# A warm-up of TensorE in three parts, a copy moved by one block, and another order of ScalarE's copies

**Profile.** One profiled execution on the slowest core, in us unless ns is written; L12 is line 12 of the kernel. 1 busy time (PEld: TensorE's weight loads), 2 busy tenths in 40 slices (PEclk: granted clock), 3 DMA queues, 4 the chain that ended last, 5 costly groups with the idle time before them and its releaser, 6 DMA issues.

```text
span 376.2 us, 5494 instructions; the slowest of 8 cores (373.9 to 376.2 us)
## 1 busy us (share of the span) xinstructions
PE 360.1 (96%) x2059; PEld 178.4 (47%) x2059; DVE 274.2 (73%) x556; ACT 169.5 (45%) x228; POOL 75.3 (20%) x139
## 2 busy tenths in 40 slices
PE   6698999999999999999999999999998999999994
PEld 4233444344444444444444445554455757555542
DVE  1476766569988648899988767896568867497684
ACT  3565567533252613565654344423435354342440
POOL 6222322320000004022321121101247323101001
PEclk9699999999999999999999999999999999999998
DMA  6999999990035553667544304014546940000001
GB/s 156 331 297 309 331 321 338 331 338 38 0 106 195 182 169 105 177 173 231 153 106 139 122 28 140 29 36 134 189 148 223 306 144 28 3 0 2 0 3 57
DMA packets 16349, 57.54 MB, mean 153 GB/s; under 512 B 2217, under 2 KB 3009, under 8 KB 13250
## 3 DMA queue, kind: packets, MB, share of 16 engines
q1 hardware_dynamic: 12530, 45.12, 39.0%
q0 software_dynamic: 1344, 7.87, 6.1%
q10 hardware_dynamic: 2448, 4.20, 2.9%
HBM read 52.45 MB, written 4.73 MB: 152 GB/s over the span
## 4 chain that ended last, share of the span: by engine, by line
PE 72%; ACT 8%; DMA 6%; DVE 5%; POOL 5%; issue 3%; SPq 0%; ACTq 0%; POOLq 0%; DVEq 0%
PE psum L1435 37%; PE psum L1535 13%; DMA arena<-in_adj 6%; ACT big L563 5%; PE psum L1468 3%; PE psum L1622 3%; POOL small L481 2%; PE psum L1416 2%; PE psum L1405 2%; PE psum L1660 1%; PE psum L1596 1%; PE psum L1585 1%; PE psum L1674 1%; PE psum L1552 1%; POOL small L480 1%
## 5 line engine op out<-in xcount | busy, mean ns | idle before, releaser
L1435 PE MATMUL psum<-big 128*128 128x512 f16 x744 | 165.4, 379 | 0.0
L1435 PEld LDWEIGHTS psum<-big 128*128 128x128 f16 x744 | 71.9, 98 | 83.1
L1535 PE MATMUL psum<-big 128*128 128x512 f16 x256 | 58.7, 379 | 0.8 <-ACT big L663 0.8
L1416 PE MATMUL psum<-big 128*128 128x512 f16 x210 | 47.9, 380 | 2.1 <-DVE big L790 1.8
L1535 PEld LDWEIGHTS psum<-big 128*128 128x128 f16 x256 | 24.2, 98 | 26.8 <-issue 1.0
L494 POOL TENSOR_SCALAR small<-small 128x1 f32<-128x1 f32 x16 | 11.2, 697 | 118.7 <-DVE small L924 118.7
L1416 PEld LDWEIGHTS psum<-big 128*128 128x128 f16 x210 | 19.5, 98 | 29.7 <-DVE big L790 8.0
L611 ACT ACTIVATE arena<-psum,small 128x512 f32<-128x512 f32 x16 | 11.0, 689 | 47.0 <-PE psum L1468 47.0
L563 ACT ACTIVATE big<-arena 128x2048 f32<-128x2048 f32 x15 | 28.5, 1897 | 2.2 <-DMA arena<-in_adj 2.2
L790 DVE SCALAR_TENSOR_TENSOR big<-arena,small,big 128x512 f16<-128x512 f32 x16 | 12.0, 750 | 20.5 <-ACT big L569 20.5
L575 ACT ACTIVATE big<-arena,small 128x512 f16<-128x512 f32 x16 | 11.5, 722 | 34.0 <-DVE arena L810 26.3
(11 more groups left out here) (258 smaller groups left out, 483.5 us busy)
## 6 DMA issues: line engine op xcount, KB each, us to landing
arena<-in_adj SPq DMA_DIRECT2D x16, 1024.0 KB, 8.8
arena<-in_x SPq DMA_DIRECT2D x16, 256.0 KB, 9.2
x_scratch<-arena ACTq DMA_DIRECT2D x16, 256.0 KB, 4.2
arena<-in_adj SPq DMA_DIRECT2D x3, 512.0 KB, 6.8
arena<-row_scratch SPq DMA_DIRECT2D x1, 1024.0 KB, 11.7
arena<-in_adjT SPq DMA_DIRECT2D x1, 1024.0 KB, 11.9
big<-in_L_w SPq DMA_DIRECT2D x1, 1024.0 KB, 13.6
arena<-in_W_k SPq DMA_DIRECT2D x1, 1024.0 KB, 7.3
```

Of the source, the lines that this page charges most:

```text
L1416: last = pe.matmul(psum[:, j, :], B[:, k, j * P:(j + 1) * P], v1[:, k, h, :], start=(k == 0 and h == 0), stop=(k == T - 1 and h == 1), ski ...
L1435: last = pe.matmul(psum[:, bank(s), :], B[:, k, i * P:(i + 1) * P], v[:, k, h, :], start=(k == first and h == 0), stop=(k == T - 1 and h = ...
L1535: last = pe.matmul(psum[:, bank(THIRD + t), :], b_turned(t, k), v3[:, k, h, :], start=(k == 0 and h == 0), stop=(k == T - 1 and h == 1), s ...
```

**Starting point.**

| | before |
|---|---|
| time, median of 3 runs | 378.58 us (378.37 to 379.09) |
| span of the profiled execution, slowest core | 376.2 us (other cores from 373.9 us) |
| PE busy | 360.1 us, 96% |
| VectorE (DVE) busy | 274.2 us, 73% |
| ScalarE (ACT) busy | 169.5 us, 45% |
| GpSimd (POOL) busy | 75.3 us, 20% |
| chain that ended last | PE 72%, ACT 8%, DMA 6%, DVE 5%, POOL 5% |

**Computes.**

```python
x = _layernorm(x + _L0_gnn_ref(x, adj, adj), axis=-1)   # 1e-8 * ones @ normalised((A + A.T) / 2) @ x
x = _layernorm(x + _L1_gnn_ref(x, adj, pairs, Wq, Wk, bq, bk), axis=-1)  # softmax over scores of pairs, masked by adj's zeros
x = _layernorm(x + _L2_gnn_ref(x, adj, ...), axis=-1)   # adj @ quantised(relu(quantised(x) @ quantised(weight)))
x = _layernorm(x + _L3_gnn_ref(x, adj, W_q, b_q, W_k, b_k, W_v, b_v), axis=-1)  # attention masked by adj, softmax, relu
```

**Change tried.** The warm-up (matmuls of 256 columns whose result isn't read) has now 40, 14 and 17 matmuls; the first part waits for the identity as before, the second for the landing of the first half of block 0 of adj, the third for the pattern of that block. VectorE copies the turned r after the pattern of block 2 instead of after that of block 1, and the sync engine sends it to DRAM one load later. In the third product's first round, ScalarE copies the first half of turned patterns before the high half of x3 instead of after it. The filler's wait for `r_turned`, ahead of block 1 in PE's queue, is as before.

```diff
-WARM_UP = 40
+WARM_UP = (40, 14, 17)
...
-                if n == SLOTS + 2:
+                if n == SLOTS + 3:

                     sp.wait_ge(S("r_turned"), 1)
                     sp.dma_start(rows_dram[0].rearrange("o (k p) -> (o k) p", p=P), r_turned)\
...
                 if m == OWN:
                     xT_out(0)
+                    turned(m + 1, 0)
                     x3_high(1)
-                    turned(m + 1, 0)
                     turned(m + 1, 1)
                     xT_out(m - 1)
...
             for k in range(1, T):
                 b_rows(k)
-                if k == 1:
+                if k == 2:
                     dve.wait_ge(S("r_psum"), 1)
                     dve.tensor_copy(r_turned, psum[0:T, HT - 1, 0:P]).then_inc(S("r_turned"), 1)
                 v1_low(k)
...
             pe.wait_ge(S("ident_f"), 1)
-            for n in range(WARM_UP):
-                pe.matmul(psum[:, 0, 0:2 * P], ident[:], mem.mean_matrix[:].bitcast(FP16), start=True, stop=True)
+            for count, (name, value) in zip(WARM_UP, (("ident_f", 1), ("first_half", 16), ("B_made", 1))):
+                pe.wait_ge(S(name), value)
+                for n in range(count):
+                    pe.matmul(psum[:, 0, 0:2 * P], ident[:], mem.mean_matrix[:].bitcast(FP16), start=True, stop=True)
```

**After the run.** Run time stayed within half a per cent, up by 0.43%.

| | before | after |
|---|---|---|
| time, median | 378.81 us (6 runs, 378.37 to 379.25) | 380.44 us (6 runs, 379.84 to 381.3) |
| ratio | | 1.0043, 95% interval 1.003 to 1.0056 |
| span of the profiled execution, slowest core | 376.2 us (core 7) | 377.3 us (core 4) |
| PE busy, matmuls | 360.1 us, 2059 | 362.4 us, 2090 |
| first matmul behind the streamed part of the first product, slowest core | 81.3 us | 83.1 us |

The kernel is slower by 1.63 us. All of it is there when the blocks of the first product have been streamed: 83.1 against 81.3 us on the slowest core. Core by core that point comes from 0.2 us earlier (core 7) to 2.8 us later (core 4), 1.2 us later on average; each of these figures is from one profiled execution.

What follows compares the result with a forecast made beforehand. PE takes the first product's sixteen blocks as they come and is busy nearly all the time past them, so head losses stay. 378.6 + 2.1 - 0.8 = 379.9 us, range 377.4 to 381.3.

Steps and rivals of the forecast that it cites:

- The mechanism at the head: First product's start: PE idles from 16.3 to about 21.9 us, then should run filler and block 1 at half clock.
- The moved copy costs +2.1 us: First product: starting 1.9 us later and losing 2 to 3 us by the clock, partly absorbed, leaves about +2.1 us.
- Later waits absorb part, and PE's own lag is what is left: First product up to block 14: waits and small gaps of 2.3 to 3.3 us absorb part of 4 to 5 us.
- The warm-up earns nothing by itself: First block: full clock, some 3.0 us, to 16.1 us, but no gain, as the next block comes at 17.66 us earliest.
- The third product gives 0.8 us: Third product: PE's 0.85 us wait for the copy of turned patterns goes, -0.8 us.
- PE is busy behind it: Third product: the rows after the copy of turned patterns keep PE full, so removing its 0.85 us wait gives -0.8 us.

**Why the prediction was right in direction and size, and where its steps missed.**

The main cause: the copy of r was moved behind block 2's pattern on VectorE, while PE's filler, which waits for it, still stands ahead of block 1 in PE's queue. PE stood idle for 3.7 to 4.7 us, its granted clock fell from 1.00 to 0.50, and filler and block 1 took up to 6.5 us instead of 3.9. With the copy alone put back the kernel took 378.27 us instead of 380.44. With the copy left where the change put it and PE's gap filled with 34 matmuls of zero weights, which change no sum, it took 378.76 us, though block 1 started nearly as late (0.2 us earlier on average): about 1.7 us of the loss is the clock, about 0.5 us the late start, and the 0.5 us is not clear of the uncertainty.

The prediction was 379.9 us, 1.3 us more than before; measured were 380.44 us, 1.63 us more. The mechanism at the head, a gap and then a low clock, was right. That the total came so close has luck in it: the gain forecast for the third product was 0.5 us too large, a gain of some 0.4 us by the warm-up was left out, and the 2.1 us for the moved copy were reached by a path that was not the one found. Point by point:

- *The moved copy costs +2.1 us.* It cost 2.2 us (380.44 - 378.27). The order in PE's queue, the idle gap and the half clock came as forecast. The sizes inside did not. The gap was expected from 16.3 to 21.9 us, longer than the 4.9 us after which the clock had been found low before; on the slowest core it ended at 20.56 us, the wait was 4.57 us, and the clock fell all the same. Block 1 was expected to start 1.9 us later and then to lose 2 to 3 us by the clock; it started 0.8 us later (21.37 against 20.58 us) and took 5.42 us against 3.20, which is 2.2 us, so block 2 started 3.0 us later, where 4 to 5 had been expected. And with the copy moved alone the kernel took 380.61 us, where I had expected at most 379.4: behind waits of only 2.4 to 4.2 us six of eight cores still ran block 1 slowly, so gaps that I had held to be too short were not, and the loss did not need the new warm-up.
- *Later waits absorb part, and PE's own lag is what is left.* The size was right, the path was not. PE worked its lag off, and by an estimate from its block times (3.88 us a block from 37.85 us on, and 7.8 us from block 14 to the end) it would have ended the streamed part at 80.6 us on the slowest core, ahead of the 81.3 us before. What reached the end was mostly another thing: VectorE had waited 3.56 us for PE's first filler sum, so block 5's pattern began at 34.77 us instead of 31.94, the load that takes its buffer went out at 36.87 us instead of 34.03, and the DMA queues, which are full in the kernel before, carried 55 GB/s from 36 to 40 us instead of 324. The blocks behind came late, and PE started block 14 at 75.34 us instead of 73.51. This is read from the traces; no run isolates it. Copying that first sum one pattern later, so as to bring the loads forward, gave 380.21 us, a difference within the uncertainty, as other waits of VectorE took its place.
- *The warm-up earns nothing by itself.* Roughly: with it and the new order the kernel took 378.27 us, with the new order alone 378.66 us, so it earns some 0.4 us, with intervals that overlap (0.9971 to 0.999 and 0.9981 to 0.9999). In the trace with both, the first block ran at full clock, every core ran block 1 as soon as its data came, and the streamed part ended at 80.1 instead of 81.3 us on the slowest core.
- *The third product gives 0.8 us.* This term was mis-sized: with the new order alone the kernel took 378.66 us against 378.92, a gain of 0.26 us. The wait of 0.85 us did go, but a chain through VectorE, GpSimd and ScalarE for x3's next tile had only 0.44 us in hand, and PE waited 0.35 us for it further on. "PE is busy behind it" does not say how much room the next wait has.

The terms as measured make -0.26 - 0.39 + 2.17 = +1.5 us. This is no check of its own: each term is the difference between two of the kernels measured, end to end, so that their sum is 380.44 - 378.92 us whatever the causes, and the 0.1 us to the 1.63 us is only the difference between the two medians of the kernel before, 378.81 and 378.92 us.

The Trainium skill, "TensorE: Matmul & The Clock Gate", in Part 1, section "What's actually happening", puts it that "the default state is throttled, and activity releases the throttle". The traces agree: behind its gap block 1 ran at a granted 0.50 (1.2 GHz), and at 1.00 (2.4 GHz) where the 34 matmuls of zero weights filled the gap. The same page of the Trainium skill, section "Wait — 56ns, not 53.3ns?", gives 426.7 ns from one matmul of 512 columns to the next at the low clock and 215.7 ns at the high one; the rows have (6.11 - 3.18) / 14 = 0.21 us more per matmul of the first block before than after, which agrees.

**What to carry to other kernels.**

When an operation that one engine waits for is moved on another engine, read the waiting engine's queue in order: what stands behind the wait is delayed too, however early its own data are. Where a change opens even a short gap in PE's work, ask what the granted clock does behind it; filling the gap with matmuls that change nothing recovered about 1.7 of 2.2 us here. Where the loads keep the DMA queues full, ask too which buffer a late engine will free late: here PE could have caught up, but the queues' empty time from 36 to 40 us was not made up. And price a removed wait by the room of the next one (0.44 us here), not by its own length (0.85 us).

**What the runs showed that I had not expected.**

- The clock's fall is not told by the length of one gap. Waits of 2.44 and 2.59 us (cores 7 and 6 with the copy moved alone) were followed by matmuls at half clock; one of 3.49 us (core 5 of the same trace) was followed by a block 1 at full clock, 3.18 us.
- It can come after PE has resumed. Core 1 with the copy moved alone idled until 21.26 us and ran its filler at full speed; the clock fell while block 1 was running, which took 4.87 us (timeline and windows):

```profile
21.26 0.59 PE L1393 MATMUL psum<-big 128*128 128x512 f16 x2 [3.69 <-DVE arena L888]
21.69 4.87 PE L1416 MATMUL psum<-big 128*128 128x512 f16 x14
```

```profile
20.00:22.00 2.00, 0.74 (x4) 0.41 (x5) 1.11 (x3) 0.61 (x2) 0.98 (x3) 1.00 1.00 342
22.00:24.00 2.00, 2.00 (x8) 0.69 (x7) 1.73 (x3) 2.00 (x3) 0.00 (x0) 0.61 0.99 344
```
